# Border and operands of the attention stage in a four-stage graph network kernel

## The edit

The turned rows of the normalized features are kept in SBUF for all 25 groups (`ht_all`), so the queries need no second transposition; ScalarE copies turned group c before the keys and values of group c-1. ScalarE brings the scaled queries from PSUM to SBUF, and VectorE splits them into bf16 parts in seven chunks of 448 elements instead of 25 groups of 128, with seven stores. The addition of H to X, the resets of the sweep state and VectorE's share of the key and value copies come ahead of the split. The opening computes `nodes` and `off_row` before `rel`; SyncE starts to load windows after nine of the opening's steps, and VectorE waits for the stored queries at the end of the opening. In the loop the transposed scores go to PSUM in interleaved order and the first scan reads them there, which drops ScalarE's copy (line 1302). One of the two merge exponentials and one of the two merge products lie in PSUM; the exponential is one ScalarE instruction for each of the two.

```diff
@@ -55,7 +55,9 @@
 
 TAKEN = tuple(range(11, NQ, 2))
 WSTEPS = 3
-ASTEPS = 13
+ASTEPS = 14
+
+AROWS = 9
 
 
 class Count:
@@ -93,6 +95,11 @@
 
 def chunk(itg, u, ring=U):
     return itg * (ring // C) + u // C
+
+
+def fours_up_to(n):
+
+    return -(-min(NB, (n + 1) * BPC) // 4)
 
 
 def blocks_of(c):
@@ -162,8 +169,12 @@
         absent = sb("absent", [P, C])
         mdiff = sb("mdiff", [P, C, HEADS])
         mrelu = sb("mrelu", [P, C, 2, HEADS])
-        mexp = sb("mexp", [P, C, 2, HEADS])
-        merge = sb("merge", [P, 2, ATS])
+
+
+        kept_exp = psum[:, 5:5 + C, 64:64 + HEADS]
+        kept = psum[:, 5:5 + C, 128:128 + ATS]
+        mexp = sb("mexp", [P, C, HEADS])
+        merge = sb("merge", [P, ATS])
 
 
         w_fold = sb("w_fold", [P, 2, D])
@@ -213,7 +224,7 @@
         prod = part(LN + 4638, C * T * 2 * P).rearrange("p (a t k) -> p a t k", a=C, t=T)
         fold_in = part(LN + 6942, 4 * W).rearrange("p (a n) -> p a n", a=2)
 
-        line = part(0, ST, HB)
+        line = psum[0:HB, 3, 0:ST]
         prefix = part(ST, ST, HB)
         best = part(2 * ST, ST, HB)
         starts = part(3 * ST, C * (ST + 1), HB).rearrange("p (b e) -> p b e", b=C)
@@ -244,6 +255,8 @@
         scales = acc[:, PK2 + NB * HEADS:PK2 + 3 * NB * HEADS].rearrange("p (r b h) -> p r b h", r=2, b=NB)
         SU2 = PK2 + 3 * NB * HEADS
         sums2 = acc[:, SU2:SU2 + 2 * BPC * ATS].rearrange("p (r b f) -> p r b f", r=2, b=BPC)
+
+        ht_all = acc[:, SU2:SU2 + NQ * P].rearrange("p (c n) -> p c n", c=NQ)
         den = stat[:, 0:HEADS, :].rearrange("p h b -> p (h b)").rearrange("p (b h) -> p b h", h=HEADS)
 
         tab = [table(f"tab{k}", NP, D) for k in range(3)]
@@ -292,9 +305,9 @@
         mlp |= {"feat_loaded": ring("mlp_feat_loaded", 2), "stored": ring("mlp_stored", 2)}
         tp = sems("tp", "agg_free", "table_ready", "sh_copied", "prod_ready", "fold_copied", "folded")
         tp |= {"sh_loaded": ring("tp_sh_loaded", U)}
-        at = sems("at", "expanded", "query_ready", "score_step", "turned", "lined", "scanned", "backed", "diffed",
+        at = sems("at", "expanded", "query_ready", "score_step", "turned", "scanned", "backed", "diffed",
                   "probed", "msg_ready", "absent_ready", "merge_step", "merge_relu", "merge_exp", "merged",
-                  "ht_ready", "ht_copied", "proj_ready", "kv_copied", "kv_taken", "q_stored", "weighed", "spread_relu",
+                  "ht_ready", "ht_copied", "proj_ready", "kv_copied", "kv_taken", "q_copied", "q_stored", "weighed", "spread_relu",
                   "normal", "out_copied", slots=UA)
         at |= {"window_loaded": ring("at_window_loaded", C),
                "starts_loaded": ring("at_starts_loaded", C), "kv_stored": ring("at_kv_stored", 4)}
@@ -654,31 +667,26 @@
             marks["q_zero"] = node.n
             layernorm(2, lambda c: add_rows(tp, c))
 
-            for c in TAKEN:
-                copy_kv(dve, V.tensor_copy, c, at["kv_taken"])
             dve.sem_inc(at["msg_ready"], UA // C)
-
-
-            for c in range(NQ):
-                blk, n = slice(4 * c, 4 * c + blocks_of(c)), blocks_of(c) * D
-                dve.wait_ge(at["proj_ready"], NQ + c + 1)
-                q, rest = (x.rearrange("p (b h d) -> p (b h) d", h=HEADS, d=DH)
-                           for x in (psum[:, 2 + c % 4, 0:n], Q[:, blk, :].rearrange("p b f -> p (b f)")))
-
-                def q_part(r):
-                    return Q16[:, blk, :, r, :].rearrange("p b h d -> p (b h) d")
-                do(V.tensor_scalar(q_part(0), q, DH ** -0.5, None, ALU.mult))
-                do(V.scalar_tensor_tensor(rest, q, DH ** -0.5, q_part(0), ALU.mult, ALU.subtract))
-                do(V.tensor_copy(q_part(1), rest))
-                step(V.tensor_tensor(q_part(2), rest, q_part(1), ALU.subtract))
-                marks[f"query{c}"] = node.n
             step(V.tensor_tensor(X[:, :, :], X[:, :, :], H[:, :, :], ALU.add))
             do(V.memset(sweep_state[:, :], 0.0))
             do(V.memset(sweep_state[:, 0:1], -1.0))
+            for c in TAKEN:
+                copy_kv(dve, V.tensor_copy, c, at["kv_taken"])
+
+
+            def q_part(n, r):
+                return Q16[:, chunk_of(n), :, r, :].rearrange("p b h d -> p (b h) d")
+            for n in range(NC):
+                dve.wait_ge(at["q_copied"], fours_up_to(n))
+                rest = Q[:, chunk_of(n), :].rearrange("p b (h d) -> p (b h) d", h=HEADS)
+                do(V.tensor_copy(q_part(n, 0), rest))
+                do(V.tensor_tensor(rest, rest, q_part(n, 0), ALU.subtract))
+                do(V.tensor_copy(q_part(n, 1), rest))
+                step(V.tensor_tensor(q_part(n, 2), rest, q_part(n, 1), ALU.subtract))
+                marks[f"query{n}"] = node.n
+            settle()
             n_at = dve.value_load(n_at_i[0:1, 0:1], min_val=1, max_val=NB * ST)
-            dve.wait_ge(at["q_stored"], 16 * (NQ + 1))
-            dve.wait_ge(cleared, 3)
-            do(V.memset(starts[:, :, ST:ST + 1], -BIG))
             for name, r in (("expanded", C), ("score_step", 2 * C), ("scanned", 2 * C), ("diffed", 1),
                             ("merge_step", 4), ("merged", C)):
                 dve.sem_inc(at[name], r)
@@ -702,13 +710,17 @@
                 then(V.tensor_tensor(window, window, more, ALU.subtract))
                 then(V.tensor_scalar(more, window, float(WA), None, ALU.mult))
                 then(V.tensor_scalar(start[:, :], base64[:, :], more, None, ALU.add))
+                then(V.tensor_scalar(nodes[:, :], start[:, :], own[:, 0:1], None, ALU.add))
+                then(V.tensor_scalar(off_row[:, :], start[:, :], float(NP), None, ALU.min))
                 then(V.tensor_tensor(rel[:, :, :], start[:, :].unsqueeze(2).to_broadcast([P, S, T]), dst[:, :, :],
                                      ALU.subtract))
                 then(V.tensor_scalar(other, phase[:, :, :], now, -FAR, ALU.not_equal, ALU.mult))
                 then(V.tensor_tensor(rel[:, :, :], rel[:, :, :], other, ALU.add))
-                then(V.tensor_scalar(nodes[:, :], start[:, :], own[:, 0:1], None, ALU.add))
-                then(V.tensor_scalar(off_row[:, :], start[:, :], float(NP), None, ALU.min))
                 then(V.tensor_scalar(off_state[:, 0:S], off_row[:, :], 1.0 / W, 1.0, ALU.mult, ALU.add))
+
+                dve.wait_ge(at["q_stored"], 16 * (NC + 1))
+                dve.wait_ge(cleared, 3)
+                then(V.memset(starts[:, :, ST:ST + 1], -BIG))
 
             def at_expand(itg, it, u):
                 g = number(itg, u, UA)
@@ -737,7 +749,7 @@
             def at_scan(itg, it, u):
 
                 n = chunk(itg, u, UA)
-                dve.wait_ge(at["lined"], n + 2)
+                dve.wait_ge(at["turned"], n + 1)
                 dve.wait_ge(at["starts_loaded"][u // C], (itg + 1) * 16 * C)
                 V.tensor_tensor_scan(prefix, starts[:, u // C, 0:ST], line, -BIG, ALU.add, ALU.max
                                      ).then_inc(at["scanned"], 1)
@@ -781,17 +793,15 @@
                 running = sums[:, bass.ds(a, 1), :].rearrange("p a (h d) -> p (a h) d", h=HEADS)
                 here = psum[:, 5 + r, 0:ATS].rearrange("p (h d) -> p h d", h=HEADS)
 
-                def scale(k):
-                    return mexp[:, r, k, :].unsqueeze(2).to_broadcast([P, HEADS, DH + 1])
-
-                def term(k):
-                    return merge[:, k, :].rearrange("p (h d) -> p h d", h=HEADS)
+                def each(x):
+                    return x.unsqueeze(2).to_broadcast([P, HEADS, DH + 1])
+                ours, theirs = (x.rearrange("p (h d) -> p h d", h=HEADS) for x in (kept[:, r, :], merge[:, :]))
                 dve.wait_ge(at["merge_exp"], g + 1)
                 dve.wait_ge(at["merged"], g + C)
-                V.tensor_tensor(term(0), running, scale(0), ALU.mult).then_inc(at["merge_step"], 1)
-                V.tensor_tensor(term(1), here, scale(1), ALU.mult).then_inc(at["merge_step"], 1)
+                V.tensor_tensor(ours, running, each(kept_exp[:, r, :]), ALU.mult).then_inc(at["merge_step"], 1)
+                V.tensor_tensor(theirs, here, each(mexp[:, r, :]), ALU.mult).then_inc(at["merge_step"], 1)
                 dve.wait_ge(at["merge_step"], 4 * g + 8)
-                V.tensor_tensor(running, term(0), term(1), ALU.add).then_inc(at["merged"], 1)
+                V.tensor_tensor(running, ours, theirs, ALU.add).then_inc(at["merged"], 1)
 
             def at_turn(here, before):
                 sums_at, peaks_at = state_columns(here, before)
@@ -1041,13 +1051,13 @@
                 wait_kv(sp, c)
                 sp.dma_start(kv_rows[:, 4 * c:4 * c + blocks_of(c), :], kv_out[:, c % 4, 0:blocks_of(c), :]
                              ).then_inc(at["kv_stored"][c % 4], 16)
-            for c in range(NQ):
-                sp.wait_ge(node.sem, marks[f"query{c}"])
-                sp.dma_start(tab_q[0:NP, :].rearrange("(p b) f -> p b f", p=P)[:, 4 * c:4 * c + blocks_of(c), :],
```

(79 more changed lines are left out.)

## The computation

```python
edge_index = jnp.stack([src, dst])
h = jnp.maximum(_layernorm(x, axis=-1), 0.0)
x = x + _L0_gnn_ref(h, edge_index, 3)             # three rounds of neighbour means
h = jnp.maximum(_layernorm(x, axis=-1), 0.0)
x = x + _L1_gnn_ref(h, edge_index, ...)           # tensor product of spherical parts
h = jnp.maximum(_layernorm(x, axis=-1), 0.0)
x = x + _L2_gnn_ref(h, Wq, Wk, Wv, Wo, edge_index)
h = jnp.maximum(_layernorm(x, axis=-1), 0.0)
x = x + _L3_gnn_ref(h, edge_index, ...)           # convolution with edge weights

def _L2_gnn_ref(x, Wq, Wk, Wv, Wo, edge_index):   # 4 heads of 8
    q = (x @ Wq).reshape(N, 4, 8); k = (x @ Wk).reshape(N, 4, 8); v = (x @ Wv).reshape(N, 4, 8)
    scores = einsum("ehd,ehd->eh", q[dst], k[src]) / sqrt(8)
    m = segment_max(scores, dst)
    e = exp(scores - m[dst])
    denom = segment_sum(e, dst)
    msg = segment_sum(e[:, :, None] * v[src], dst)
    return x + (msg / max(denom, 1e-16)).reshape(N, 32) @ Wo
```

## Baseline

| | |
|---|---|
| median of 3 runs | 12144.55 us (12139.07 to 12146.65) |
| profiled execution | 12140.65 us, span 12138.6 us |
| busy over the span | GpSimd 73%, TensorE matmul 69%, ScalarE 49%, VectorE 37% |
| chain that ended last | POOL 51%, issue 27%, DMA 6%, PE 6%, DVE 4%, ACT 3% |
| mean of one indirect gather | 945 ns (first stage), 944 ns (second), 971 ns (attention), 944 ns (fourth) |
| mean of one VectorE operation on 128x448 f32 (line 397) | 626 ns |
| GpSimd idle before the attention gathers | 576.0 us, 510.7 us of it "issue" |

### Profiler output for the unedited kernel

One profiled execution on the slowest core, in us unless ns is written; L12 is line 12 of the kernel. 1 busy time (PEld: TensorE's weight loads), 2 busy tenths in 40 slices (PEclk: granted clock), 3 DMA queues, 4 the chain that ended last, 5 costly groups with the idle time before them and its releaser, 6 DMA issues.

```text
span 12138.6 us, 218768 instructions
## 1 busy us (share of the span) xinstructions
PE 8364.3 (69%) x36930; PEld 6320.0 (52%) x36930; DVE 4500.6 (37%) x13441; ACT 5966.6 (49%) x20068; POOL 8920.3 (73%) x9404
## 2 busy tenths in 40 slices
PE   5666666666666666666588888865555556888888
PEld 3333333333333333333488888854444446888888
DVE  2111112111111211111222222256666667777776
ACT  3333333333333333333344444446666666777777
POOL 6777777777777777777677777757777775777776
PEclk9999999999999999999999999975555555555555
DMA  2222222223222222222111111134444443555554
GB/s 62 53 53 53 53 53 54 53 53 53 53 53 53 55 53 53 53 53 53 42 17 17 17 17 17 17 83 112 111 112 111 112 110 87 120 120 120 120 120 111
DMA packets 1589075, 825.24 MB, mean 68 GB/s; under 512 B 1038830, under 2 KB 1493746, under 8 KB 1588897
## 3 DMA queue, kind: packets, MB, share of 16 engines
q1 hardware_dynamic: 1288353, 593.61, 19.4%
q0 software_dynamic: 300672, 231.08, 11.6%
HBM read 598.15 MB, written 225.35 MB: 68 GB/s over the span
## 4 chain that ended last, share of the span: by engine, by line
POOL 51%; issue 27%; DMA 6%; PE 6%; DVE 4%; ACT 3%; POOLq 1%; DVEq 1%; ACTq 0%; SPq 0%
POOL rows L1141 42%; POOL arena L1141 9%; DMA arena<-tab_kv,idx 3%; DMA rows<-tab_cv,idx 2%; PE psum L1446 2%; ACT dist L1212 1%; PE psum L1466 1%; PE psum L1437 1%; ACT psum L1394 1%; ACT onehot L1217 1%; POOLq L1148 1%; DMA rows<-tab,idx 1%; PE psum L1647 1%; DMA rows<-tab_tp,idx 1%; DVE arena L909 0%
## 5 line engine op out<-in xcount | busy, mean ns | idle before, releaser
L1141 POOL DMA_INDIRECT rows<-tab,idx x4698 | 4437.7, 945 | 1491.5 <-issue 1428.0
L1466 PE MATMUL psum<-onehot,rows 128*33 128x64 f32 x9396 | 1323.7, 312 | 2261.0 <-ACT onehot L1217 1119.1
L1212 ACT ACTIVATE dist<-iota,rel 128x64 f32<-128x64 f32 (+1 forms) x9396 | 2648.9, 345 | 259.2 <-DVE off L484 99.1
L1466 PEld LDWEIGHTS psum<-onehot,rows 128*33 128x33 f32 x9396 | 960.1, 168 | 3396.6 <-issue 3195.6
L524 DVE TENSOR_TENSOR acc<-acc,psum 33x64 f32 (+1 forms) x2610 | 542.6, 208 | 5003.9 <-PE psum L1466 4892.8
L1141 POOL DMA_INDIRECT arena<-tab_kv,idx x1566 | 1520.6, 971 | 576.0 <-issue 510.7
L1141 POOL DMA_INDIRECT rows<-tab_cv,idx x1566 | 1478.7, 944 | 575.5 <-issue 530.0
L1233 ACT ACTIVATE arena<-psum,b 64x384 f32<-64x384 f32 x522 | 301.1, 577 | 3227.4 <-PE psum L1437 3227.4
L1141 POOL DMA_INDIRECT rows<-tab_tp,idx x1566 | 1478.9, 944 | 529.7 <-issue 455.3
L1217 ACT ACTIVATE onehot<-dist,one 128x192 f32<-128x192 f32 (+1 forms) x3132 | 1506.3, 481 | 316.6
L1647 PE MATMUL psum<-onehot,arena 128*128 128x64 f32 x6264 | 1472.1, 425 | 216.2 <-DVE arena L915 212.2
(11 more groups left out here) (211 smaller groups left out, 7761.8 us busy)
## 6 DMA issues: line engine op xcount, KB each, us to landing
tab_w<-arena SPq DMA_DIRECT2D x522, 384.0 KB
arena<-tab_w SPq DMA_DIRECT2D x522, 384.0 KB
arena<-tab_dst SPq DMA_DIRECT2D x522, 192.0 KB
rows<-tab,idx POOLq DMA_INDIRECT x4698, 2.4
arena<-in_feat SPq DMA_DIRECT2D x522, 48.0 KB
rows<-tab_tp,idx POOLq DMA_INDIRECT x1566, 2.4
arena<-tab_kv,idx POOLq DMA_INDIRECT x1566
rows<-tab_cv,idx POOLq DMA_INDIRECT x1566
```

Source lines behind the costliest of these rows:

```text
L1141: pool.indirect_dma_start(into[0:n_rows, u, j, 0:width], None, source[:, :], bass.IndirectOffsetOnAxis(ap=idx[0:n_rows, u, j:j + 1], axis= ...
L1212: ins = A.activation(dist[:, j * width:(j + 1) * width], iota[:, 0:width], ACT.Square, bias=rel[:, bass.ds(it * ring + u, 1), j])
L1466: ins = M.matmul(psum[0:D + 1, u % 2, 0:W], rows[:, u, j, 0:D + 1], onehot[:, u, j, :], start=(j == 0), stop=(j == T - 1))
```

## Expected

The prediction took GpSimd's indirect gathers to pace the attention loop. Its terms, 21 us at the border and 24 us in the loop, summed to 45 us, giving 12,099 us, with a range of 12,080 to 12,124 us.

## Timing with the edit

The kernel now needs 0.58% less time.

The changed kernel takes 12074.33 us (12071.82 to 12077.32) against 12143.93 us before: ratio 0.9942, 95% interval 0.9932 to 0.9952, a gain of 69.6 us. The profiled execution has a span of 12069.8 us, 68.8 us shorter.

The account below looks back on a forecast made before the run.

Parts of the forecast that it names:

- The bound: Attention loop: the indirect gathers on the GpSimd queue pace it, following each other at 0.94 us plus 0.30 us.
- The split starts some 4 us sooner: Border: the query split starts some 4 us sooner, since ScalarE no longer waits for each projection.
- It stays under the 27.2 us of wait: Border: the 21 us gain stays under GpSimd's 27.2 us wait for the first message, so nearly all counts.
- The query side: Border: 8 us from splitting in seven chunks, 3.5 us from the addition, 4 us from loading first windows earlier.
- round-off: Border: the sum 8 + 4 + 3.5 + 4 was rounded up for lost semaphore turns to 21 us.
- The loop's size: Attention loop: 55 to 60% of the 42 us gather excess removed by PSUM operands of first scan and merge, 24 us.
- One small exponential comes in; neither paces the loop: Attention loop: ScalarE loses the copy of line 1302 and gains one small exponential; neither paces the loop, no size given.
- The rival: Loop: longer PSUM operations and new ScalarE-VectorE waits outpace gathers, 0.4 us on 174 chunks, 70 us, 12,194 us; slower 0.04.

## Looking back

### Why the forecast had the direction and missed the size

The main cause of the outcome: GpSimd's gathers pace the attention stage from first to last, and they start 18.5 us sooner and no longer wait 27 us for the first message. The earlier start comes from the order of ScalarE's two copies in the key and value stage (with the old order alone put back the kernel took 17.9 us more), the vanished wait from the shorter query side (with that alone put back it took 22.0 us more). Together, with some slower early gathers, this makes 43.9 us of the 68.8 us; the loop gives 25.6 us, and the rest of the kernel takes 0.7 us more.

- **The bound was right.** The forecast took GpSimd's gathers, 0.94 us and 0.30 us between them, as what paces the stage, and they did before and after. No other engine's wait took their place: after the change GpSimd never waits more than 0.31 us for a message.
- **"The split starts some 4 us sooner" is the step that failed.** The split of the queries started 20.9 us sooner (8030.19 to 8009.31). The key and value stage in front of it, which the forecast left at its length, was paced by ScalarE and TensorE waiting for each other in turn: ScalarE copied the turned rows of a group and then waited for that same group's projection. With the copy of the next turned rows ahead of the keys and values of the last group, two of the late groups take 1.54 us instead of 3.27 us. With only that order put back the first gather came at 8031.24 instead of 8013.00 and the kernel took 12090.27 us against 12141.05 us before the change, a gain of 50.8 us, which would have been inside the range. The cue was there before the change, in the waits from 7980 to 8028 us (in total, times, longest) and in the timeline:

```profile
ACT arena L1279 <- PE psum L1533: 28.6, 17, 2.3
PE psum L1533 <- ACT ht L1274: 15.6, 18, 1.4
```

```profile
8012.56 1.19 PE L1533 MATMUL psum<-x_diag,ht 128*128 128x256 f32 x2 [0.80 <-ACT ht L1274]
8015.82 1.19 PE L1533 MATMUL psum<-x_diag,ht 128*128 128x256 f32 x2 [0.80 <-ACT ht L1274]
```

- **TensorE also became faster in that stage, which no term had.** The first eight of the 25 groups took 19.4 us before and 12.5 us after, with a pair of matmuls at 1.19 us in both; that is the order alone. The other sixteen took 27.3 us before and 14.1 us after, and there a pair takes 0.67 us after the change. While pairs took 1.19 us, groups of the changed kernel followed each other at about 1.10 us at best (7991.97 to 7993.07), which would have made 17.6 us. By this estimate 3 to 4 us of the 20 us are TensorE's, and the rest are waits that are gone.
- **"It stays under the 27.2 us of wait" was wrong as a cap.** It took the start of the gathers as fixed. They wait for the stored keys and values, so the shorter stage moved them too, and the gain at the border is the sum of an earlier start (18.5 us) and a wait that is gone (26.9 us), less 1.5 us by which the first 27 gathers got longer. The forecast said 21 us.
- **The query side was right in kind and priced too low.** Forecast: 8 us for the split beyond its start, 3.5 us for the addition, 4 us for the windows, with round-off some 17 us. The split fell from 29.8 us to 14.8 us, 15 us instead of 8: its 14 casts took 0.39 us and not the 0.65 us assumed for each of the 28 operations, and the 3 us set aside to fill it did not show. The addition (3.4 us) left the path, and VectorE's idle time ahead of the first window fell from 4.87 us to 0.69 us. With split, addition and opening as before, a wait of 25.62 us came back and the span rose by 22.0 us.
- **The loop's size came out right in part by luck.** Forecast 24 us, measured 25.6 us. The forecast put it down to the PSUM operands of the first scan and of the merge, and held the second scan and the message fixed. Counted over all 1538 gathers of the loop, what they lasted beyond 0.94 us fell from 45.2 to 19.6 us. The first scan's part fell from 24.3 to 0.5 us, as the forecast had it, most of it by the operand (with the operands back it was 20.3 us). The merge's fell only from 1.5 to 0.7 us (one of its two products read PSUM before, too, and with its operands back in SBUF the loop took 1.8 us more). The two parts held fixed both moved and cancelled: gathers beside the product of the message went from 5.6 to 0 us, those beside the second scan from 2.5 to 8.1 us. A further 8.3 us, 6.9 us after, stand beside the comparison of node numbers, which reads one wide SBUF operand and a number for each partition, and which the forecast did not count.
- **It is the place of the operand, not the saved copy.** With the first scan's operand copied to SBUF again the loop took 12.9 us more; with the same copy made into PSUM it took 4.2 us less than the changed kernel. By the Trainium skill, page "SBUF — State Buffer", section "SBUF: two separate sides", VectorE and GpSimd share a port pair that one of them holds for a whole instruction, where VectorE has two SBUF inputs (there said of a GpSimd operation that reads SBUF). The trace agrees for the scan, beside which a gather took 1.24 us with two SBUF operands and 0.94 us with one, but only where the scan was running as the gather started: begun 0.59 us into a gather, the scan left it at 0.94 us.
- **"One small exponential comes in; neither paces the loop" hid the other part.** With both kinds of operands in SBUF the loop was still 13.0 us shorter than before the change. With, on top of that, one exponential in place of two, and without the wait for the peaks that came with the second, it took 22.5 us more. No gather was lengthened beside the message with two exponentials and 43 were with one, by 0.25 us on average, 10.7 us in all; the second scan took 8.8 us more and the first 3.2 us more. So the exponentials act on the gathers by when VectorE's operations fall, and those that count are the message and the scans, hardly the merge itself (0.7 us). Whether the second instruction or the wait moves them was not told apart.
- **What stays open:** the loop of before behind the changed border took 1968.8 us, in the kernel before 1959.8 us. An estimated 3 us of the 9.0 us belong to that one execution, whose gathers were 2 ns longer in the other stages, too; for the rest the same instructions met the gathers at other moments (the second scan cost 8.9 us instead of 2.5 us). Where the loop starts relative to the gathers and where tiles lie in SBUF differ, and neither was varied alone.
- **The rival did not come about.** The new waits between ScalarE and VectorE and the PSUM operands made none of the operations that got one longer: the first scan takes 931 ns against 935 ns before, the product that is kept 187 ns against 190 ns, and the loop became shorter.

### What to carry to other kernels

Where an engine alternates between two jobs of a pipeline, let it do the first job of the next item ahead of the second job of the last one: two engines that wait for each other in turn here took 19.4 us for eight groups, and 12.5 us in the other order, with TensorE's matmuls as long as before. When a wait is about to vanish, ask whether the other side of it moves as well; a cap taken from the wait holds only if the waiting engine's own start is fixed. And when indirect gathers pace a loop, look at the mean of one gather beside other stages, and at what VectorE is doing when a gather starts: the cost shows there and in no wait, and a change elsewhere can move it from one operation to another.

### What the runs showed of the hardware

Changes that touch no gather moved the mean gather between 953 and 979 ns, with GpSimd's list of waits unchanged (37.5 to 38.4 us for the message). Such a cost is busy time of the pacing engine and not idle time, and is found only by comparing means.

In the key and value stage a pair of 128x256 matmuls of TensorE, one group's, took 1.19 us before. In the changed kernel it took 1.19 us up to 7993 us and 0.67 us from 7994 us on, and from a pair's start to the start of the next transposition 0.85 us (7988.59 to 7989.44) and then 0.50 us (7994.04 to 7994.54), while the granted clock of both kernels reads 1.00, the level of 2.4 GHz, in the windows on either side. Windows of 5 us before and after (busy us and count of PE, PEld, DVE, ACT, POOL, PEclk, DMA share, GB/s), the kernel before first:

```profile
7995.00:8000.00 5.00, 3.31 (x8) 1.87 (x9) 1.92 (x6) 1.76 (x7) 0.00 (x0) 1.00 0.28 107
```

```profile
7995.00:8000.00 5.00, 3.83 (x16) 2.39 (x17) 3.84 (x7) 3.34 (x13) 0.00 (x0) 1.00 0.67 250
```

TensorE did 16 matmuls in 3.83 us after and 8 in 3.31 us before, at the same granted clock of 1.00. Another execution shows the change of level that these rows hide. In the changed kernel with only the merge operands back in SBUF the granted clock reads 0.50 (1.2 GHz) in this stage up to here, and it rises to 1.00 just where the pair goes from 1.19 us (7992.64) to 0.67 us (7995.90):

```profile
7992.00:7994.00 2.00, 2.00 (x7) 1.30 (x6) 1.58 (x4) 1.46 (x8) 0.00 (x0) 0.50 0.50 187
7994.00:7996.00 2.00, 2.00 (x8) 1.26 (x7) 2.00 (x1) 1.56 (x7) 0.00 (x0) 0.58 0.65 248
7996.00:7998.00 2.00, 1.64 (x8) 0.94 (x8) 1.66 (x5) 1.36 (x5) 0.00 (x0) 1.00 0.65 245
```

The kernel with the operands of both scan and merge back in SBUF, and the one with one exponential on top of that, show the same rise. So pairs of 1.19 us go with the lower level, and the reading of 1.00 beside such pairs cannot be right. With ScalarE's copies in the old order the pairs stay at 1.19 us throughout. Ahead of the rise TensorE was busy 4.05 of the 5 us from 7990 in the changed kernel; the kernel before was busy 4.20 of the 5 us from 8010 and its pairs stayed at 1.19 us, so what brought the rise is open. By the Trainium skill, page "TensorE: Matmul & The Clock Gate", section "Seeing it yourself", the trace's clock events have been seen to be unreliable on this chip; the rows here agree in that the durations changed by a factor of 1.8 and the granted clock of the changed kernel did not.

The same three kernels were profiled at a mean granted clock of 0.50 over the whole kernel, the others at 0.83. The difference is one of the record and not of TensorE: in the first stage the windows from 1000 to 1200 us read 0.50 and 1.00, and a 128x64 matmul of that stage takes 312 ns at either reading. So these runs do not tell what TensorE's clock is worth to the kernel as a whole.
